# Spare TensorE products at 13 waits of a two-layer attention and expert kernel

**Profile.** One profiled execution on the slowest core, in us unless ns is written; L12 is line 12 of the kernel. 1 busy time (PEld: TensorE's weight loads), 2 busy tenths in 40 slices (PEclk: granted clock), 3 DMA queues, 4 the chain that ended last, 5 costly groups with the idle time before them and its releaser, 6 DMA issues.

```text
span 436.5 us, 6300 instructions
## 1 busy us (share of the span) xinstructions
PE 334.4 (77%) x2144; PEld 239.4 (55%) x2144; DVE 252.5 (58%) x679; ACT 149.9 (34%) x270; POOL 109.1 (25%) x122
## 2 busy tenths in 40 slices
PE   0757687788989868989986987944938499999930
PEld 0754454377784658875575972334824265666510
DVE  3466852567867795887776872475662053633216
ACT  1343124534536413447322444512122032333310
POOL 9036520015503011613001723001220022232330
PEclk9975869989969996989986985895758699999985
DMA  8958993280073300056300047051028712222017
GB/s 232 370 166 243 286 293 78 44 323 5 11 116 72 79 5 2 0 75 120 74 12 0 2 64 132 2 226 63 10 64 126 115 45 71 69 75 66 31 48 241
DMA packets 41535, 44.23 MB, mean 101 GB/s; under 512 B 8221, under 2 KB 38895, under 8 KB 41376
## 3 DMA queue, kind: packets, MB, share of 16 engines
q1 hardware_dynamic: 37616, 37.21, 34.5%
q0 software_dynamic: 2624, 5.96, 4.3%
q10 hardware_dynamic: 1264, 0.66, 0.6%
HBM read 19.19 MB, written 15.64 MB: 80 GB/s over the span
## 4 chain that ended last, share of the span: by engine, by line
PE 58%; DVE 15%; DMA 10%; ACT 6%; SPq 5%; issue 4%; POOL 2%; ACTq 0%; POOLq 0%; DVEq 0%
PE bank L224 22%; PE bank L816 8%; PE bank L834 4%; PE bank L648 4%; PE bank L637 4%; DMA ex<-in_wo 4%; DVE nm L1325 3%; DMA q_hat<-ex 3%; PE bank L600 3%; PE bank L769 2%; PE bank L485 2%; PE bank L755 2%; SPq L289 2%; DMA back<-xs_scratch 1%; PE bank L825 1%
## 5 line engine op out<-in xcount | busy, mean ns | idle before, releaser
L438 POOL TENSOR_TENSOR h_lo<-arena,h_hi 128x512 fp32r<-128x512 f32 x16 | 20.4, 1273 | 129.5 <-ACT h_hi L981 129.4
L224 PE MATMUL bank<-t_hi,w_hi 128*128 128x256 f32 x120 | 42.2, 352 | 11.3 <-ACT arena L995 6.1
L1325 DVE TENSOR_REDUCE nm<-bank 128x2 f32<-128x512 f32 x64 | 40.8, 683 | 10.4 <-PE bank L600 10.1
L412 POOL DMA_INDIRECT ys_scratch<-q_hat,back x23 | 22.6, 984 | 79.2 <-ACT q_hat L981 76.8
L1496 DVE TENSOR_TENSOR q_hat<-bank,q_hat 128x256 f32<-128x256 f32 x23 | 9.7, 423 | 54.6 <-ACT q_hat L1105 54.6
L224 PE MATMUL bank<-w_hi,h_hi 128*128 128x256 f32 x96 | 34.3, 357 | 7.6 <-DVE h_lo L1255 7.5
L981 ACT ACTIVATE arena<-bank 128x512 f32<-128x512 f32 (+2 forms) x48 | 24.3, 506 | 42.8 <-PE bank L769 12.2
L224 PE MATMUL bank<-t_lo,w_hi 128*128 128x256 f32 x120 | 37.3, 311 | 0.0
L224 PE MATMUL bank<-t_hi,w_lo 128*128 128x256 f32 x120 | 37.0, 309 | 0.0
L224 PEld LDWEIGHTS bank<-t_hi,w_hi 128*128 128x128 f32 x120 | 26.7, 223 | 14.3 <-ACT arena L995 7.6
L224 PE MATMUL bank<-w_lo,h_hi 128*128 128x256 f32 x96 | 32.0, 333 | 0.0
(11 more groups left out here) (217 smaller groups left out, 786.6 us busy)
## 6 DMA issues: line engine op xcount, KB each, us to landing
xs_scratch<-q_hat SPq DMA_DIRECT2D x9, 1028.0 KB, 15.2
q_hat<-qk_sp SPq DMA_DIRECT2D x48, 128.0 KB, 3.6
ex<-in_experts SPq DMA_DIRECT2D x8, 768.0 KB, 6.8
k_hat<-qk_sp SPq DMA_DIRECT2D x24, 128.0 KB, 3.6
arena<-xs_scratch SPq DMA_DIRECT2D x23, 128.0 KB, 2.0
ex<-in_w SPq DMA_DIRECT2D x2, 1024.0 KB, 14.3
arena<-ys_scratch SPq DMA_DIRECT2D x8, 256.0 KB, 4.5
c_decay<-in_c_decay POOLq DMA_DIRECT2D x1, 1024.0 KB, 9.3
```

The costliest lines, as they stand in the source:

```text
L224: ins = pe.matmul(dst, lhs[a], rhs[b], start=first and i == 0, stop=last and i == 2, skip_group_check=True)
L412: pool.indirect_dma_start(ys_dram, bass.IndirectOffsetOnAxis(ap=back[:, k:k + 1], axis=0), y_sb[k % 2], None, bounds_check=2 * NTOK - 1, o ...
L438: pool.tensor_tensor(out=h_lo[:, i % 2, :], in0=hm[i % 2], in1=h_hi[:, i % 2, :].bitcast(F32), op=ALU.subtract).then_inc(S["h_lo"], 1)
L1325: dve.tensor_reduce(nm[:, :, slot(h):slot(h) + 1], bank[3 * (h % 2)][:].rearrange("p (j t) -> p j t", j=NJ), AX.X, ALU.max).then_inc(S["ma ...
```

**Starting point.**

| | us |
|---|---|
| median of 3 runs | 436.19 (434.69 to 439.61) |
| the profiled execution's own time | 438.29 |
| its span in the trace | 436.5 |
| TensorE matmul busy | 334.4 (77%, 2144 products) |
| VectorE busy | 252.5 (58%) |
| ScalarE busy | 149.9 (34%) |
| GpSimd busy | 109.1 (25%) |
| mean granted TensorE clock | 0.856 of full speed |

**Computes.**

```python
xn = _layernorm(x)
x = x + L0_attn(xn, wq, bq, wk, bk, wv, bv, wo, bo) + L0_ffn(xn, Wr, br, W1, W2)
xn = _layernorm(x)
x = x + L1_attn(xn, Wq, Wk, Wv, Wo, Wg1, Wg2, norm_weight) + L1_ffn(xn, gate_kernel, wi_0, wi_1, wo)

# L0_attn: rotary q, k; softmax(q k^T) v; output product
# L0_ffn:  top 4 of 16 blocks by a router; gelu(xf W1^T) * mask; W2
# L1_attn: silu(q), silu(k) rotated; (q k^T * decay) v + (q * decay_q) S; gated group RMS norm; Wo
# L1_ffn:  top 2 of 8 experts; silu(x wi_0) * (x wi_1) * weight; wo
```

**Patch.** A helper `fill(dst, n)` issues n products of 128 x 128 weights with 512 columns, both taken from the high parts of the weights, into a bank. Nobody reads what they write and they signal nothing. They are put in 13 places of TensorE's list, between one piece and the wait of the next; the bank is one that the next piece writes, or one that is free there. Counted over the steps there are 175 of them. No other engine's list changes.

```diff
+            def fill(dst, n):
+
+                for i in range(n):
+                    pe.matmul(dst[:, :], w_hi[:, 0:P], w_hi[:, 0:512], start=True, stop=True)
+
...
             def a_maxima(b):
+                fill(bank[4], 5)
                 pe.wait_ge(S["nm_sp"], b + 1)
...
                 if more:
                     for i in range(AHEAD):
                         a_qkv(b + 1, i, beside=beside)
+                if not more:
+                    fill(bank[0], 7)
                 pe.wait_ge(S["nm_in"], (b + 1) * 32)
...
             a_vr(0, bank[0])
+            fill(bank[2], 14)
             weights(1, True)
             a_products(0, 0)
             a_products(0, 1)
             a_products(0, 2)
             a_mask(0, True)
+            fill(bank[3], 3)
             pe.wait_ge(S["mask_t"], 1)
...
-            a_scores(0, 2)
-            a_scores(0, 3)
-            a_scores(0, 4)
-            a_scores(0, 5)
-            a_scores(0, 6)
-            a_scores(0, 7)
+            for pair in range(2, 8):
+                a_scores(0, pair)
+                fill(bank[4], 3)
             a_ffn_out(0, 2)
...
                 a_turn_cat(b)
                 if more:
+                    fill(bank[3], 3)
                     a_mask(b + 1)
+                    fill(bank[3], 2)
+                else:
+                    fill(bank[3], 6)
                 a_project(b)
                 b_turn_back(b - 1)
                 if more:
                     a_start(b + 1)
+                fill(bank[7], 9 if more else 32)
                 b_turn(b)
                 b_turn_cat(b - 1)
+                fill(bank[5], 6)
                 b_project(b - 1)
...
             b_gate(last)
+            fill(bank[4], 12)
             b_turn_qk(last)
+            fill(bank[4], 8)
             pe.wait_ge(S["tg"], B)
             b_state(last)
             pe.wait_ge(S["rows"], 1)
+            fill(bank[4], 9)
             ats = []
             tile_turn(0)
```

**Effect.** The kernel now needs 3.2% less time.

The changed kernel takes 423.68 us (median of 4 runs, 421.83 to 431.24) against 437.19 us for the kernel before in the same runs; the ratio is 0.9677, 95% interval 0.9591 to 0.9764. The ratio leaves out the run of 431.24 us, which was in a slow state (granted clock 0.937, where the other three have 0.948 to 0.957). The execution that was profiled took 421.83 us, with a span of 420.0 us.

The account below looks back on a forecast made before the run. TensorE was taken to bound the kernel (58% of the chain of waits), partly at half clock. About half of a 26 us ceiling, with a 1.3 us start delay, was put as 436.2 - 14 = 422 us, range 411 to 433.

Parts of the forecast that it names:

- The main cause: TensorE's clock falls towards 0.5 after its waits, some 118 us at 1.2 GHz; added products may keep it up.
- The price of an added product: Each of the 175 products of 512 columns costs about 0.24 us, 42 us in all, laid into waits.
- The largest single term: The 36 products of 8.03 us would take about 4.3 at full clock, a gain of 3.7 us.
- The ceiling: TensorE's 53 us of work on the chain at half clock would become 27: at most 26 us, about half taken.
- Two things that the forecast named without a size: Reasons for taking about half the ceiling: some clock drops stay, and some batches are longer than their wait.
- The delay at the start: The 14 products at the start, 3.3 us, delay the Gelu that starts at 26.19 by about 1.3 us.
- The way to the other side: Clock stays low, added products take 0.48 us each, batches outlast waits by some 10 us: near 446 us; slower, chance 0.09.

**Why the prediction held in its time, and which of its steps did not.**

**The main cause: TensorE's clock over its waits.** The kernel before runs 112.6 us at 1.2 GHz, the changed one 27.3 us, and the kernel goes from 437.19 to 423.68 us. That the clock is the cause and not the mere presence of a product ahead of a wait is shown by the kernel with one product of 8 columns at each place: clock and time stay as before (0.855 to 0.878; ratio 1.0006). The forecast of 422 us, range 411 to 433, rested on this, and this step held.

The trace shows the order of events at one place: where the batch of 32 products ahead of the last step's transposes is left out, TensorE waits 7.7 us for VectorE, then eight transposes take 1.97 us instead of 1.26 and six added products 0.427 us each instead of 0.233; the mean granted clock of the 12 us around them is 0.62 and not 1.00. The Trainium skill, page "TensorE: Matmul & The Clock Gate", section "HAM oscillation — how this bites in real kernels", tells of a loop whose every wait for data throttles the engine again, so that each next piece starts at half clock. The trace agrees: 7.7 us of waiting, then 0.427 us a product.

**The price of an added product held.** Forecast were about 0.24 us each and 42 us for all 175; measured were 0.233 us (six in 1.40 us), which makes 41 us. The same page of the Trainium skill, section "Back-to-back issue gap", gives for an isolated gap N/2.4 + 2.5 ns at full clock, 216 ns for 512 columns, and N/1.2, 427 ns, at half, but about 131 ns for a product of 512 columns in a sustained stream of weight loads and products. The traces, with a weight load for every product, have 233 ns and 427 ns: near the first figure and at the second, and not the 131 ns.

**The largest single term held in size, but not as the worth of its batch.** The 36 products behind the last step's longest wait took 8.03 us before and 4.43 us now, 3.6 us less, where 3.7 were forecast. But leaving the 32 products out costs only 2.0 us at that place (9.21 us instead of 7.19 from the transposes to the end of the 36), since the six added products further on bring the clock up as well, 0.9 us into the 36. So a place's gain is not simply what shrinks behind it: it depends on what the next place would do without it. Over the whole kernel the loss without the 32 lies between 2.4 us (medians) and 4.3 us (profiled executions), and the runs don't settle where.

The forecast also took the block of twelve products of 2.94 us and one of 1.42 us for the same block. They are two: with the clock up, the block of 2.94 us takes 1.70 us, a factor of 1.7 and not 2.1.

**The ceiling was sized too low, what was reached is a smaller part of it, and the two misses cancel: that the sum came within 2 us is in part luck.** The forecast put 118 us at half clock (summed over stretches of the trace it is 112.6; its own reading of the digits adds up to at most 116) and TensorE at 45% of the chain there, 53 us, and so a ceiling of 26 us, of which half would come. Read stretch by stretch, the chain has 65 us of TensorE's work at half clock (58% of 111 us), a ceiling of 32 us; 13.5 us came, about four tenths. The forecast's sum doesn't close either: half of 26 is 13, less the 1.3 us by which it had the start delayed is 11.7, which gives 424.5 us; it took off 14.

Two things that the forecast named without a size can account for the rest; how much each took is read from two traces and was not tested. First, drops that stay: 27 us at half clock remain, with 16 us of TensorE's work on the chain, so the ceiling of what was removed is (65 - 16)/2 = 24 us. Second, the added products are not all in slack: 2.8% of the changed kernel's chain, 11.8 us, is made of them. And where TensorE got faster, DMAs and their queue carry more of the chain (10% and 5% before, 12% and 6% after).

**The delay at the start did not happen.** The forecast said that the 14 products ahead of the first feed-forward block would delay its Gelu by about 1.3 us. The block ends at 26.47 us, but ScalarE is busy loading the Gelu's table from 25.83 to 27.11 us, and the Gelu starts at 27.13. In the kernel before, without the batch, it starts right behind the table load as well (load from 26.19 to 27.47, Gelu at 27.48). The step that failed was to take the chain's first ScalarE piece of that line, 1.28 us long, for the Gelu; the Gelu itself takes 0.60 us.

**The way to the other side exists, but by another step.** It was said that the clock might stay low, so that the batches would cost twice and outlast their waits, ending near 446 us. The clock did not stay low. But with every batch twice as long the kernel takes 444.85 us (ratio 1.0224) at a mean clock of 0.966: overlong batches alone suffice to lose, at full clock. Some 65 us of that kernel's chain are added products; the 64 of them that stand where the wait is 7.7 us take 14.54 us. A batch is cheap only up to the length of its wait.

**Gains add up along the chain.** With the batches of the last step and behind it alone the kernel gains 1.83%, with the others alone 1.26%; the whole has 3.23%. In the trace with the others alone, a lead of 9.1 us over the kernel before at the load that opens the last softmax is still 9.0 us at the last store of the expert stage. The trace of before is that of an execution 2.4 us above the median, and the runs put the gain of the others alone at 5.5 us (2.7 to 8.4). Which of the 13 places carry their weight one by one was not measured, apart from the batch of 32.

**What to carry to other kernels.**

Read the granted clock beside the chain: where a piece behind a wait takes much longer than with the clock up (here one block of twelve products took 2.94 us at half clock and 1.70 in the changed kernel), the wait costs more than its length, and products into a free bank can buy that back. Size each batch by the wait in the trace at full-clock price (32 x 0.233 = 7.5 us for 7.7 us of wait) and not longer: twice as much turned 3.2% of gain into 2.2% of loss. Then look how much of the chain the added products themselves have become, and what a batch is worth given its neighbours.

**What was not expected of the hardware.**

In the kernel before the wait of 7.7 us is followed by eight transposes, a second wait of 1.5 us, and 36 products that take 8.03 us. With six added products in the second wait but none in the first (the changed kernel without its batch of 32), the 36 take 4.68 us, though the wait of 7.7 us is as long as before and the transposes are as slow: 9.21 us instead of 11.50 from the transposes to the end of the 36. In the kernel before the granted clock is 0.50 to the end of the 36; here it rises 0.9 us into them. So at this place filling the short wait alone saved 2.3 us, and filling the long one as well another 2.0 us; I had put nearly the whole gain on the long one.
